# C product before input term in each slot of GpSimd's program

### Which function is being tuned?

```
dts = softplus(dt @ W_dt + b_dt)                     # (b, l, 1024)
dA  = exp(dts[..., None] * A)                        # (b, l, 1024, 16)
dBu = dts[..., None] * Bm[:, :, None, :] * hs[..., None]
state = dA_t * state + dBu_t                         # a scan over the 1024 tokens
y_t   = sum over n of state[..., n] * Cm_t[n]
y = (y + hidden * D) * silu(gate);  out = y @ W_out
```

### Which lines change?

The input term of the slot moves from ahead of the C product to behind it. The slot's other work on GpSimd keeps its place behind both.

```
                 for s in range(SLOTS):
                     e, g = divmod(s, NG)
-                    input_term(now, e, g)
                     if s >= 2:
                         pe, pg = divmod(s - 2, NG)
                         if pg in POOL_GROUPS[pe]:
                             c_product(now, pe, pg)
                     elif done is not None and NG - 2 + s in POOL_GROUPS[ET - 1]:
                         c_product(done, ET - 1, NG - 2 + s)
+                    input_term(now, e, g)
                     if e + 1 < ET and g == DT_OF_UNIT[3]:
                         input_of(now, e + 1)
```

### What did one profiled run look like?

The page is one execution under the profiler, slowest core; times in us unless marked ns, Lnnn a source line. Parts: engine busy times, 40 slices in busy tenths (PEclk is TensorE's granted clock), DMA queues, the critical chain, the costliest instruction groups (busy, mean ns, idle before and its releaser), DMA issues. The chain is left out here.

```text
span 3363.8 us, 29230 instructions
## 1 busy us (share of the span) xinstructions
PE 2788.3 (83%) x6880; PEld 1277.9 (38%) x6880; DVE 2520.1 (75%) x3006; ACT 1419.3 (42%) x2181; POOL 2178.2 (65%) x1359
## 2 busy tenths in 40 slices
PE   8577889788787988887888888788756599899998
PEld 3123344333333433333333333333323466444443
DVE  2599899889988988999899789989895222244445
ACT  3355656455544655554556455554422122100000
POOL 0587789688668968976898698679964200233433
PEclk9789999889888989988999899998878799999999
DMA  3412401131022114010311121121001488622221
GB/s 110 163 69 72 176 23 46 49 137 41 29 74 89 42 33 142 23 37 27 128 35 38 46 98 38 32 91 43 25 4 38 158 273 270 240 85 72 74 64 55
DMA packets 117444, 276.57 MB, mean 82 GB/s; under 512 B 22080, under 2 KB 22336, under 8 KB 112800
## 3 DMA queue, kind: packets, MB, share of 16 engines
q1 hardware_dynamic: 83872, 218.45, 19.4%
q0 software_dynamic: 25088, 39.59, 3.4%
q10 hardware_dynamic: 8320, 16.78, 1.3%
HBM read 226.28 MB, written 92.80 MB: 95 GB/s over the span
## 5 line engine op out<-in xcount | busy, mean ns | idle before, releaser
L497 POOL TENSOR_TENSOR h_buf<-dtu,b_bc 128x1024 f32<-128x1024 f32 x512 | 1207.1, 2365 | 239.8 <-PE y_p L881 226.1
L881 PE MATMUL y_p<-h_buf,ident 128*128 128x512 f32 x2048 | 1069.2, 656 | 233.3 <-POOL h_buf L507 205.3
L698 ACT ACTIVATE a_p<-dts,par 128x512 f32<-128x512 f32 x1024 | 669.6, 682 | 791.3 <-DVE h_buf L1077 541.0
L881 PEld LDWEIGHTS y_p<-h_buf,ident 128*128 128x128 f32 x2048 | 410.8, 208 | 813.5 <-issue 457.1
L507 POOL TENSOR_TENSOR h_buf<-h_buf,c_bc 128x1024 f32<-128x1024 f32 x216 | 512.6, 2373 | 91.4 <-ACT state L680 49.0
L1066 DVE TENSOR_TENSOR_SCAN a_p<-a_p,state,h_buf 128x512 f32<-128x512 f32 x296 | 363.8, 1274 | 42.4 <-POOL h_buf L497 34.6
L821 PE MATMUL hid_p<-xnt,wp 128*128 128x512 f32 x512 | 276.4, 670 | 116.6 <-DVE hs L1049 96.3
L1066 DVE TENSOR_TENSOR_SCAN a_p<-a_p,h_buf 128x512 f32<-128x512 f32 x296 | 345.8, 1213 | 34.2 <-POOL h_buf L497 28.2
L1077 DVE TENSOR_TENSOR h_buf<-a_p,c_bc 128x1024 f32<-128x1024 f32 x296 | 360.5, 1218 | 4.2
L1066 DVE TENSOR_TENSOR_SCAN h_buf<-a_p,state,h_buf 128x512 f32<-128x512 f32 x216 | 264.1, 1267 | 39.5 <-POOL h_buf L497 29.3
L1066 DVE TENSOR_TENSOR_SCAN h_buf<-a_p,h_buf 128x512 f32<-128x512 f32 x216 | 251.0, 1207 | 33.4 <-POOL h_buf L497 26.9
(11 more groups left out here) (152 smaller groups left out, 3196.2 us busy)
## 6 DMA issues: line engine op xcount, KB each, us to landing
b_bc<-bc_scratch SPq DMA_DIRECT2D x64, 512.0 KB, 7.8
c_bc<-bc_scratch SPq DMA_DIRECT2D x64, 512.0 KB, 7.9
we<-in_wexp SPq DMA_DIRECT2D x32, 1024.0 KB, 7.0
wp<-in_wpack SPq DMA_DIRECT2D x66, 256.0 KB, 2.7
wg<-in_wgate SPq DMA_DIRECT2D x64, 256.0 KB, 2.7
xe_scratch<-xf ACTq DMA_DIRECT2D x8, 2048.0 KB, 7.6
xe<-xe_scratch SPq DMA_DIRECT2D x32, 512.0 KB, 3.8
ye_scratch<-yo POOLq DMA_DIRECT2D x32, 512.0 KB, 7.3
```

What stands on the lines that cost most here:

```text
L497: nc.gpsimd.tensor_tensor(h_buf[:, g % RING], dtu[:, e % 2, :].unsqueeze(1).to_broadcast((P, GN, CH)), b_bc[:, g * GN:(g + 1) * GN, :], AL ...
L698: nc.scalar.activation(bank_of(g, k), dts[:, e % 2, :], ACT.Exp, scale=a_neg[:, e, n:n + 1]).then_inc(a_exp, 1)
L881: mm = nc.tensor.matmul(y_p[:], ident[:], h_buf[:, g % RING, k, :], start=False, stop=(g == NG - 1 and k == GN - 1))
```

### How fast was the old version?

| | before |
|---|---|
| median of 3 runs | 3357.36 us |
| profiled execution, its own time | 3365.48 us |
| span of the trace | 3363.8 us |
| PE (TensorE) busy | 2788.3 us, 83% |
| DVE (VectorE) busy | 2520.1 us, 75% |
| POOL (GpSimd) busy | 2178.2 us, 65% |
| ACT (ScalarE) busy | 1419.3 us, 42% |
| DVE, of the 300 us from 1300 | 276.61 us |
| POOL, of the same 300 us | 230.98 us |
| PE, of the same 300 us | 245.35 us |
| DVE, PE, POOL, of the 23 us from 1137 | 22.43, 21.02, 19.88 us |
| DVE waits for the input term (L497) | 62.9 us in 54 waits and 56.2 us in 43 |

### What was expected?

VectorE was taken to set the pace in the mixer, busy 22.43 of 23.00 us. Some 8.5 us per chunk over 8 chunks is 68 us, less 13 us: +55 us, forecast 3412 us, range 3375 to 3455.

### What happened to the run time?

Slower: a run takes 0.75% more time than it did.

The changed kernel takes 3385.66 us (median, 3383.55 to 3389.57), the kernel before beside it on the same chip 3358.99 us. The ratio is 1.0075 (0.75% slower), interval 1.0052 to 1.0097. The profiled execution has a span of 3382.5 us, 18.7 us more than before, and nearly all of that lies in the mixer: from the last scan to the end both traces take 810 us. The medians are 26.7 us apart; the profiled execution of the kernel before was itself 3365.48 us, so its trace accounts for 18.7 of them.

The account below looks back on a forecast made before the run.

Parts of the forecast that it names:

- the direction and the place: Mixer, scan of group 6: GpSimd waits for group 4's scan first, VectorE starts about 1.9 us late; slower, chance 0.85.
- The size of the new waits: Mixer, VectorE's waits for input terms: some 8.5 us per chunk, 68 us over 8 chunks, less 13 us.
- other slots: Slots with one GpSimd group: 4.7 us of GpSimd work against some 3.7 on VectorE, 2 to 3 us lost per chunk.
- waits at the unit's start: Start of each mixer unit: old waits that the new ones replace, 13 us taken off.
- wait ahead of group 6, units 1 to 5: Units with both groups 4 and 5 on GpSimd: about three of eight lose most, 5.7 us per chunk.
- what is given back: Mixer: 13 us off for replaced waits at the unit's start; the sum has no term for VectorE's busy time.
- The other side that the prediction named: Input terms' 226.1 us waiting for TensorE matter; VectorE's 119 us of waits shrink a fifth, about 3335 us; faster 0.05, within 0.5% 0.10.

### Why the time came out as it did

**The main cause.** GpSimd's input term of group 6 lost its lead over VectorE's scan. In the old order it was made while VectorE was still scanning groups 4 and 5; in the new one GpSimd first waits for the scan of group 4, makes its C product (2.36 us), then the input term (2.36 us), while VectorE has only one pair of scans (2.4 us) to do, where GpSimd also makes the C product of group 5. VectorE's wait there is 2.51 us in the unit shown, where there was none. Over the whole trace the waits ahead of group 6 grew from 2.7 to 124.1 us. With the new order in that one slot of each unit, the kernel took 3401.19 us against 3368.84 us, 1.0% slower; with the new order everywhere except there, 3328.69 us, 1.1% faster. The change as a whole: 3385.66 us against 3358.99 us, 0.75% slower.

**What the prediction said of the direction and the place.** It said that GpSimd would wait for the scan of group 4, that VectorE would start the scan of group 6 about 1.9 us late, and that the C product would gain little. That held: the distance between the scans of groups 4 and 6 grew by 2.16 us, from 5.26 to 7.42 us.

**The size of the new waits.** The prediction summed 5.7 us per chunk for units in which GpSimd makes the C products of both groups 4 and 5, and 2 to 3 us per chunk for other slots, 68 us in all, and took off 13 us for old waits at the unit's start: 55 us of waits, net. VectorE's waits for input terms grew by 91.5 us (119.1 to 210.6). Term by term, from the two traces, with the units of a chunk counted from 0 (us):

| term | prediction | traces |
|---|---|---|
| wait ahead of group 6, units 1 to 5 (GpSimd makes the C products of groups 4 and 5) | +46 | +66.9 |
| other slots: group 6 in units 0, 6 and 7, where GpSimd makes the C product of group 4 alone | +22 for all other slots | +54.4 |
| other slots: groups 1 to 5 and 7 | in the +22 | -14.5 |
| waits at the unit's start, group 0 | -13 | -15.4 |
| VectorE's busy time | none | -60.9 |
| VectorE's waits for `out_p`, TensorE's output projection | none | -10.5 |
| sum | +55 | +20 |

So the waits ahead of group 6 were sized too small, in all units that have them. In units 1 to 3 one took 2.5 to 2.9 us on average and not 1.9, in part because the old scan started behind a small step that took 0.62 us there and takes 0.19 us now. The prediction also left out that in even chunks (counted from 0) the C product waits for ScalarE's copy of the state: idle time of C products until that copy grew from 49.0 to 194.5 us. With the copy made by GpSimd itself, the waits ahead of group 6 in even chunks were 47.6 us instead of 73.4, and those in odd chunks stayed at 50.7; the distance between the orders was 15 us (0.49%) instead of 27, a difference that isn't clear of noise. By the unit starts in the two traces the even chunks lost 12.4, 3.5, 6.7 and 5.4 us, and the odd ones changed by +0.6, -0.1, -2.0 and -7.1 us: on the whole the odd chunks got all of their new waits back.

**The step that failed: what is given back.** The prediction's sum holds waits alone. It took VectorE's busy time as fixed, and so put what the change gives back there at nothing. Against +91.5 us of waits for input terms the traces have -60.9 us of busy time and -10.5 us of waits for `out_p`; that leaves 20 us, near the 18.7 us of the two spans. The busy time isn't fixed: small VectorE steps that read two SBUF tensors ran until GpSimd's instruction of that moment ended. A one-column step started at 1171.84 and ended at 1173.30; GpSimd's instruction ended at 1173.28. Of the 176 steps of one to three columns, 129 took more than 0.3 us in the kernel before and 105 in the changed one, and every one of these ended within 0.03 us of a long GpSimd operation. In the new order GpSimd sits idle ahead of its C products (324.9 us, 91.4 before) and so holds fewer of these steps. Part of this is shown by a run: with the shift steps written so that they read one SBUF tensor, the one-column ones took 199 ns in either order instead of 825 and 479, the old order went down to 3340.92 us from 3368.84, and the new order stood 36.0 us above it, at 3376.95 us, where the change alone had cost 27 us; this growth is only just clear of noise. For the other small steps, those of the convolution's tail and of the routing, it is read from the traces (123.8 to 102.8 us, 12.4 to 3.4 us) and no run isolates it. Why the waits for `out_p` fell is not shown.

The Trainium skill, "SBUF — State Buffer", section "SBUF: two separate sides", describes the pair of ports that VectorE and GpSimd share as an exclusive lock, held by whichever starts first for its whole instruction, and counts VectorE operations with two SBUF inputs among those that need it, against a GpSimd operation that reads SBUF, as the input term and the C product do. By that the held step must end with GpSimd's instruction, and the trace agrees to 0.02 us.

**The other side that the prediction named.** It was that the 226.1 us in which input terms waited for TensorE's sums are what matters, and that VectorE's waits would shrink with them. Those waits fell to 38.8 us, and VectorE's waits for input terms grew by 91.5 us. GpSimd's wait for TensorE was slack: in the stretch shown the input term was early. There is a gain in the change, 40 us with the slot of group 6 left as it was, but it comes by VectorE's busy time (43.0 us less) and 17.5 us less waiting for TensorE, while the waits for input terms still grew by 23.9 us.

### What carries over to other kernels?

Where a helper engine feeds an engine that sets the pace, look for each item at who is ahead: work that a third engine could get later without loss must not stand in front of what the pacing engine wants next, above all where its items come in a row and no other work lies between. A swap of order in a loop is rarely one effect: try it slot by slot, since here the new order in one slot of eight cost 1.0% by itself, and in the seven others together it gained 1.1%. And read the duration of small steps beside the neighbour's timeline: the one-column step of 0.8 us on average was a wait in disguise here, and a form that reads one SBUF tensor got rid of it.

### What was not expected of the hardware?

- VectorE's steps of one to three columns took from 0.13 to 2.66 us by what GpSimd was doing; they read two SBUF tensors, and each of those above 0.3 us ended within 0.03 us of a long GpSimd operation. The shift's multiply with one SBUF tensor and a per-partition scalar took 199 ns on average in both orders, also while GpSimd was in the middle of an operation.
- The busy share of an engine can fall while the kernel gets slower: VectorE went from 2520.1 to 2459.2 us busy at a span 18.7 us longer.
